# A graph-attention layer on one core: attention woven between the MLP's up-products, the softmax a cycle ahead, and the rounding residue on GpSimd

## The diff under test

The loop turn `cycle(i)` has the MLP of group i-1, the attention of group i, and now also the q, k, v products, the first scores and the first half of the softmax of group i+1. TensorE's order puts the transposes, attends and projections of graphs 0 and 1 between single up-chunks, and scores are made for two graphs at once. The softmax has a buffer for all four graphs and is normalised in place; the masked scores are formed negated with their minimum, so that the minimum is the bias of exp with scale -1 and the negation falls away. ScalarE computes one Gelu per chunk into `h_f32` and copies it, rounded, to `h_hi`; GpSimd subtracts the two in `hidden_lo` instead of VectorE. PSUM banks are dealt out anew, and three of four value copies are on ScalarE.

The core of the diff (the first and last cycles are cut):

```diff
 (TensorE)
+            def cycle(i):
+                m = i - 1
+                mlp_up(i, m, 0)
+                mlp_up(i, m, 1)
+                transpose_probs(i, 0, True)
+                mlp_up(i, m, 2)
+                wait(pe, y_ok, Y_START + m * G - 1)
+                attend(i, 0)
+                mlp_up(i, m, 3)
+                transpose_probs(i, 1, True)
+                mlp_up(i, m, 4)
+                project(i, 0)
+                mlp_up(i, m, 5)
+                attend(i, 1)
+                mlp_up(i, m, 6)
+                transpose_x(i + 1)
+                mlp_up(i, m, 7)
+                project(i, 1)
+                wait(pe, h_ok, m * FC + 6)
+                scores(i, 1)
+                q_k(i + 1, m)
+                wait(pe, qk_ok, i * 4 + 4 + 1)
+                mlp_down(m, 0, DOWN_BANKS[0])
+                transpose_probs(i, 2, True)
+                scores(i + 1, 0)
+                attend(i, 2)
+                values(i + 1, (0, 1))
+                wait(pe, y_ok, Y_START + m * G + 1)
+                mlp_down(m, 1, DOWN_BANKS[1], range(FC // 2))
+                transpose_probs(i, 3, True)
+                project(i, 2)
+                attend(i, 3)
+                values(i + 1, (2, 3))
+                project(i, 3)
+                mlp_down(m, 1, DOWN_BANKS[1], range(FC // 2, FC))
+                wait(pe, x2_ok, i * G + G)
+                mlp_down(m, 2, DOWN_BANKS[2])
+                wait(pe, max_ok, i * G * KC + G * KC + 2 * KC)
+                mlp_transpose(i)
+                wait(pe, y_ok, Y_START + m * G + 2)
+                mlp_down(m, 3, DOWN_BANKS[3])
 (ScalarE)
-                    act.activation(h_hi[:, f, nodes], ps[:, up_bank(f, half), nodes], ACT.Gelu,
-                                   bias=ff_bias[:, f:f + 1]).then_inc(h_hi_ok, 1)
+            def hidden_hi(m, f, half=None):
+                nodes = nodes_of(half)
+                wait(act, h_ok, done_before(m, FC, half) + (f + 1))
+                act.copy(h_hi[:, f, nodes], h_f32[:, f, nodes]).then_inc(h_hi_ok, 1)
+            def hidden(i, m, with_next):
+                gelu(m, 0)
+                hidden_hi(m, 0)
+                gelu(m, 1)
+                probs_T(i, 0)
+                hidden_hi(m, 1)
+                gelu(m, 2)
+                attn_hi(i, 0)
+                hidden_hi(m, 2)
+                gelu(m, 3)
+                probs_T(i, 1)
+                hidden_hi(m, 3)
 ...
 (VectorE)
-            def gelu_lo(m, meanwhile=lambda f: None, half=None):
-                nodes = nodes_of(half)
-                for f in range(FC):
-                    meanwhile(f)
-                    wait(dve, h_hi_ok, done_before(m, FC, half) + (f + 1))
-                    dve.tensor_tensor(h_lo[:, f, nodes], h_f32[:, f % 4, nodes], h_hi[:, f, nodes], ALU.subtract).then_inc(h_lo_ok, 1)
+                    last = dve.tensor_tensor_reduce(prob[:, j, h, :], ps[:, SCORES + r, at:at + P], mask[:, j, :], -1.0, 3.0e38,
+                                                    ALU.add, ALU.min, row_min[:, j, h:h + 1])
+                residual(i, 3)
+                rsqrt(1, i, 1)
+                x2_hat_b(i)
 ...
 (GpSimd)
+            def hidden_lo(m, chunks, half=None):
+                nodes = nodes_of(half)
+                for f in chunks:
+                    wait(pool, h_hi_ok, done_before(m, FC, half) + (f + 1))
+                    nc.gpsimd.tensor_tensor(h_lo[:, f, nodes], h_f32[:, f, nodes], h_hi[:, f, nodes],
+                                            ALU.subtract).then_inc(h_lo_ok, 1)
+            def tail(i):
+                normalise(i, 3, 0)
+                add_o_bias(i + 1, 0)
+                add_o_bias(i + 1, 1)
+                normalise(i, 3, 1)
+                normalise(i + 1, 0, 0)
+                add_o_bias(i + 1, 2)
+                normalise(i + 1, 0, 1)
+                add_o_bias(i + 1, 3)
+                normalise(i + 1, 1, 0)
+                normalise(i + 1, 1, 1)
+            def cycle(i):
+                m = i - 1
+                for j in range(G):
+                    add_b2(m, j)
+                hidden_lo(m, range(4))
+                ln1(i + 1)
+                hidden_lo(m, range(4, FC))
+                normalise(i, 2, 0)
+                normalise(i, 2, 1)
+                make_mask(i + 1)
+                x2_hat_a(i)
+                tail(i)
```

More of the change, by code:

```diff
@@ L36 @@
 RS_STEPS = 10
+Y_START = 5
 BANK_COLS = 512
[L40 to L45, removed]
+ATT = 7
+PT = 0
+XT = 0
+X2T = 4
+DOWN_BANKS = (6, 6, 7, 6)
+LAST_DOWN_BANKS = (6, 7, 6, 6)
+END_BANKS = (7, 6, 7, 6)
+QK_BANKS = (6, 7, 0, 1)
+V_BANKS = (0, 1, 0, 1)
+SCORES = 2
+UP_BANKS = (2, 3, 4, 5, 2, 3, 6, 6)
+END_UP_BANKS = (2, 3, 0, 1)
 def wait(eng, sem, value):
@@ L262, in transpose_x, with q_k @@
                 wait(pe, x_hat_ok, i * G + G)
-                wait(pe, max_ok, i * G * KC)
                 transpose_group(x_hat, XT, pe_xT)
-            def q_k(i, products):
-                for b in products:
+            def q_k(i, m):
+                wait(pe, xT_hi_ok, i * KC + KC)
+                for b in range(2 * KC):
                     n, c = divmod(b, KC)
                     cols = slice(c * P, (c + 1) * P)
[L271 to L274, removed]
+                    if b == 0 and m is not None:
+                        wait(pe, h_ok, m * FC + FC)
+                    if b == 1:
+                        wait(pe, x2_ok, i * G - G + 2)
+                    split_mm(ps[:, QK_BANKS[b], :],
                              [(w_hi[:, n, k, cols], w_lo[:, n, k, cols], xT_hi[:, k, :], xT_lo[:, k, :])
@@ L307, in transpose_probs, with scores @@
[L307 to L317, removed]
+            def scores(i, pair):
+                if pair == 0:
+                    wait(pe, qk_ok, i * 4 + 4)
+                    wait(pe, max_ok, i * G * KC)
+                else:
+                    wait(pe, max_ok, i * G * KC + 2 * KC)
+                for j in (2 * pair, 2 * pair + 1):
+                    rows = slice(j * P, (j + 1) * P)
+                    for c in range(KC):
+                        for r in range(R):
+                            part = slice(r * D, (r + 1) * D)
+                            at = (j % 2) * KC * P + c * P
+                            last = pe.matmul(ps[:, SCORES + r, at:at + P], qT[part, c, rows], kT[part, c, rows],
+                                             start=True, stop=True)
+                last.then_inc(pe_score, 1)
@@ L337, in project, with mlp_transpose @@
                 wait(pe, oT_lo_ok, i * G + (j + 1))
[L338 to L344, removed]
+                split_mm(ps[:, ATT, 0:H], [(oT_hi[:, k, :], oT_lo[:, k, :], w_hi[:, 3, k, :], w_lo[:, 3, k, :])
+                                           for k in range(KC)]).then_inc(pe_wo, 1)
+            def mlp_transpose(m, half=None):
                 if half != 1:
@@ L397, in last_mlp_down, with down_product @@
[L397 to L412, removed]
+            def down_product(bank, j, f):
+                rows = slice(j * P, (j + 1) * P)
+                pe.matmul(ps[:, bank, 0:H], h_hi[:, f, rows], w2_hi[:, f, :], start=(f == 0), stop=False)
+                pe.matmul(ps[:, bank, 0:H], h_hi[:, f, rows], w2_lo[:, f, :], start=False, stop=False)
+                return lambda: pe.matmul(ps[:, bank, 0:H], h_lo[:, f, rows], w2_hi[:, f, :], start=False, stop=(f == FC - 1))
@@ new lines, in mlp_down, with last_mlp_down @@
+            def mlp_down(m, j, bank, chunks=range(FC)):
+                for f in chunks:
+                    if j == 0:
+                        wait(pe, h_hi_ok, m * FC + (f + 1))
+                    lo_product = down_product(bank, j, f)
+                    if j == 0:
+                        wait(pe, h_lo_ok, m * FC + (f + 1))
+                    last = lo_product()
+                if chunks[-1] == FC - 1:
+                    last.then_inc(pe_w2, 1)
+            def last_mlp_down(m, j):
+                hidden = done_before(m, FC, j // 2)
+                if j == 0:
+                    wait(pe, x2_ok, m * G + G)
+                else:
+                    wait(pe, y_ok, Y_START + m * G + (j - 1))
+                for f in range(FC):
+                    wait(pe, h_hi_ok, hidden + (f + 1))
+                    lo_product = down_product(END_BANKS[j], j, f)
+                    wait(pe, h_lo_ok, hidden + (f + 1))
+                    last = lo_product()
@@ new lines, in last_cycle @@
+            def last_cycle():
+                i, m = NG - 1, NG - 2
+                mlp_up(i, m, 0)
+                mlp_up(i, m, 1)
+                transpose_probs(i, 0, False)
+                mlp_up(i, m, 2)
+                wait(pe, y_ok, Y_START + m * G - 1)
+                attend(i, 0)
+                mlp_up(i, m, 3)
+                transpose_probs(i, 1, False)
+                mlp_up(i, m, 4)
+                project(i, 0)
+                mlp_up(i, m, 5)
+                attend(i, 1)
+                mlp_up(i, m, 6)
```

(286 more changed lines are left out.)

430 lines of the change are left out of this document (146 added, 284 removed).

## The computation

```python
nx = _layernorm(x, ln1_g, ln1_b)
q = (nx @ Wq + bq).reshape(B, S, HEADS, HEAD_DIM)      # k, v alike
scores = jnp.einsum('bqhd,bkhd->bhqk', q, k) / np.sqrt(HEAD_DIM)
scores = jnp.where(adj_mask[:, None, :, :], scores, NEG)
attn = jax.nn.softmax(scores, axis=-1)
out = jnp.einsum('bhqk,bkhd->bqhd', attn, v).reshape(B, S, H) @ Wo + bo
x = x + out
nx = _layernorm(x, ln2_g, ln2_b)
return x + jax.nn.gelu(nx @ W1 + b1, approximate=False) @ W2 + b2
```

## Where the time went without the edit

| | us |
|---|---|
| median of 3 runs | 799.44 (798.25 to 800.53) |
| the profiled execution, time | 801.03 |
| its span in the profile | 799.2 |
| TensorE matmul busy | 751.8 (94%) |
| TensorE weight load busy | 663.0 (83%) |
| VectorE (DVE) busy | 567.9 (71%) |
| ScalarE (ACT) busy | 547.1 (68%) |
| GpSimd (POOL) busy | 366.4 (46%) |
| mean granted TensorE clock | 0.981 |

### One profiled run, no edit

How to read it: one execution, slowest core, us unless ns; L and a number is a source line. 1 busy time by engine, 2 the same in 40 slices (tenths; PEclk the granted TensorE clock), 3 DMA queues, 4 the chain that set the end, 5 groups by cost and what they waited for, 6 DMA issues and landing times.

```text
span 799.2 us, 20304 instructions
## 1 busy us (share of the span) xinstructions
PE 751.8 (94%) x6380; PEld 663.0 (83%) x6380; DVE 567.9 (71%) x2407; ACT 547.1 (68%) x1628; POOL 366.4 (46%) x380
## 2 busy tenths in 40 slices
PE   3958999999999999999999999999999999999988
PEld 3847888888888888888888888888888888888878
DVE  5376778777776777777787777778777777876663
ACT  3534958768495876849587684958768594866853
POOL 3254454535445453544545354454535445453230
PEclk9868999999999999999999999999999999999989
DMA  6101001010100001010000101000010100000000
GB/s 196 36 1 31 9 21 30 20 36 13 43 7 20 29 20 36 13 43 7 23 26 20 36 13 43 7 25 25 20 36 13 43 7 27 22 20 9 14 14 27
DMA packets 31763, 21.49 MB, mean 27 GB/s; under 512 B 12800, under 2 KB 31488, under 8 KB 31744
## 3 DMA queue, kind: packets, MB, share of 16 engines
q1 hardware_dynamic: 28656, 21.11, 8.5%
q10 hardware_dynamic: 3088, 0.14, 0.3%
HBM read 12.86 MB, written 8.39 MB: 27 GB/s over the span
## 4 chain that ended last, share of the span: by engine, by line
PE 52%; issue 15%; POOL 11%; DVE 10%; ACT 10%; DMA 1%; ACTq 0%; DVEq 0%; POOLq 0%
PE ps L250 25%; PE ps L393 11%; ACT prob L543 7%; POOL x_hat L903 7%; PE ps L320 5%; POOL prob_n L922 4%; PE ps L330 3%; DVE st L633 3%; PE ps L257 3%; PE ps L303 1%; PE ps L412 1%; DMA g2c<-in_L_gnn_ln_g 1%; DVE oT_lo L708 1%; ACT oT_hi L554 1%; ACT x2T_hi L522 1%
## 5 line engine op out<-in xcount | busy, mean ns | idle before, releaser
L922 POOL TENSOR_TENSOR prob_n<-prob,inv_sum 128x512 f32<-128x512 f32 x128 | 131.9, 1042 | 243.9 <-DVE inv_sum L700 243.9
L543 ACT ACTIVATE prob<-masked,neg_max 128x128 f32<-128x128 f32 x512 | 198.9, 393 | 7.2 <-DVE neg_max L693 7.0
L393 PE MATMUL ps<-w_hi,h_hi 128*128 128x256 f32 x480 | 141.2, 294 | 0.0
L393 PE MATMUL ps<-w_lo,h_hi 128*128 128x256 f32 x480 | 135.6, 282 | 0.0
L393 PE MATMUL ps<-w_hi,h_lo 128*128 128x256 f32 x480 | 135.4, 282 | 0.0
L903 POOL TENSOR_SCALAR x_hat<-x_in,mv,rstd 128x256 f32<-128x256 f32 x62 | 89.1, 1448 | 80.4 <-DVE rstd L665 80.4
L689 DVE CUSTOM_DVE_ANT_0 masked<-ps,mask 128x128 f32<-128x128 f32 x512 | 117.2, 285 | 7.1 <-PE ps L303 7.1
L734 DVE TENSOR_TENSOR h_lo<-h_f,h_hi 128x512 fp32r<-128x512 f32 (+1 forms) x136 | 88.6, 660 | 35.9 <-ACT h_hi L566 30.7
L250 PE MATMUL ps<-x2T_hi,w_hi 128*128 128x512 f32 (+1 forms) x272 | 104.9, 388 | 1.7 <-ACT x2T_hi L522 0.7
L250 PE MATMUL ps<-x2T_hi,w_lo 128*128 128x512 f32 (+1 forms) x272 | 103.2, 381 | 0.0
L564 ACT ACTIVATE h_f<-ps,ff_bias 128x512 f32<-128x512 f32 (+1 forms) x136 | 96.0, 706 | 4.7 <-PE ps L250 4.5
(11 more groups left out here) (94 smaller groups left out, 1652.3 us busy)
## 6 DMA issues: line engine op xcount, KB each, us to landing
x_in<-in_x SPq DMA_DIRECT2D x16, 512.0 KB, 3.6
out<-y_out SPq DMA_DIRECT2D x64, 128.0 KB, 1.7
adj_in<-in_adj SPq DMA_DIRECT2D x16, 64.0 KB, 3.2
stage_b<-in_L_gnn_W SPq DMA_DIRECT2D x1, 1024.0 KB, 9.5
stage_c<-in_L_gnn_W SPq DMA_DIRECT2D x1, 1024.0 KB, 11.1
stage_a<-in_L_gnn_Wq SPq DMA_DIRECT2D x1, 256.0 KB, 5.3
stage_a<-in_L_gnn_Wk SPq DMA_DIRECT2D x1, 256.0 KB, 7.1
stage_a<-in_L_gnn_Wv SPq DMA_DIRECT2D x1, 256.0 KB, 7.4
```

Source lines behind the costliest of these rows:

```text
L393: last = pe.matmul(ps[:, WB, 0:H], *passes[n], start=(n == 0), stop=(n == 3 * FC - 1))
L543: last = act.activation(prob[:, j % 2, h, :], masked[:, j % 2, h, :], ACT.Exp, bias=neg_max[:, j % 2, h:h + 1], accum_out=row_sum[:, j % 2 ...
L922: nc.gpsimd.tensor_tensor(prob_n[:, j % 2, hs, :], prob[:, j % 2, hs, :], inv_sum[:, j % 2, hs].unsqueeze(2).broadcast_to([P, R, S]), ALU. ...
```

## Measured

The kernel now needs 9.0% more time.

The changed kernel takes 870.12 us (868.4 to 873.51, 4 runs) against 798.85 us for the kernel before, measured beside it (797.6 to 800.53, 4 runs). The ratio is 1.0898, with a 95% interval of 1.0873 to 1.0924: 71.3 us or 9% slower. The profiled execution took 868.62 us, its span 866.8 us.

The account below looks back on a forecast made before the run. The prediction took TensorE as the bound in the steady part: a cycle of about 47.2 us against 46.5, times 14, adds 10 us, and the edges give back about 3, making 806 us, range 782 to 824.

Parts of the forecast that it names:

- TensorE sets the time in the steady part: Steady part: TensorE, 97.6% busy from 300 to 400 us, sets the time; only idle time, 2.4 us per 100, can be won.
- forecast cycle of 47.2 us: Steady loop: a cycle of about 47.2 us against 46.5, times 14 = +10 us.
- 1.1 us of visible waits: Steady cycle on TensorE: the change removes about 1.1 us of visible waits.
- the first stall: TensorE at the next group's x_hat, wanted at 13.3 to 14 us but ending at 15 to 16: 1 to 2 us.
- hidden ones: Steady cycle: some hidden waits are removed besides the visible ones, with no size of their own given.
- The wait for GpSimd's x_hat behind four residues: GpSimd must finish four residues before the next group's x_hat, so TensorE stalls 1 to 2 us a cycle.
- The wait for the second layer norm's roots: Near the cycle's end: the second layer norm's chain, about 5.3 us, under 4.3 us of down-products: about 1 us more.
- the schedule of what lies on the path: Timing within a cycle of GpSimd, ScalarE, VectorE and TensorE, giving stalls of 1 to 2 us and about 1 us.
- the sum: Whole kernel: +10 us over 14 cycles, less about 3 at the edges, makes 806 us.
- its two stalls: Per cycle on TensorE: 1 to 2 us at x_hat and about 1 us at the second layer norm.
- The residue: GpSimd gains eight tensor operations a cycle, each costing about its normalise, 1042 ns: 8.3 us on top of about 23.
- The edges: Start and end give back about 3 us: 9 us of products move into the half-idle start, against a slower end chain.

## Afterwards

### Why it was slower, and where the prediction failed

The main cause of the 71 us is the load of the next group's x. In the loop SyncE issued it behind the four stores of the finished group, and the new order put the last of those stores at the end of a cycle and the first use of the new x, VectorE's statistics, at the head of the next. In one cycle of the trace the buffer was free at 331.05 us and the load was issued at 338.96 us. VectorE sat 4.87 us there, 68.4 us over the span, with the copy that the first attend needs queued behind. With only the load put ahead of the stores the kernel took 825.17 us instead of 870.12: 45 of the 71 us. The rest are the waits for two layer norms, priced below, less what the new order gains.

Where the 45 us lay is known in part. TensorE's visible wait for that copy fell by 32 us in that run. The granted clock gives part of the rest. After the 2.5 us wait in this cycle TensorE was granted half its clock (0.65, then 0.50, so the 1.2 GHz level instead of 2.4), and 512-column products that follow each other every 0.23 us came every 0.43. Five cycles between 122 and 682 us show a clock of 0.97 or less, 9.7 us of lost clock in all (0.03 x 51 us four times, 0.07 x 51 us once); with the load early each stretch of 100 us from 100 to 700 us shows 1.00. The remaining 3 us, and 4 us by which the wait for GpSimd's x_hat grew, stay without an account.

Putting that copy ahead of the statistics and leaving the load late gave 849.99 us, with a new wait of 26.8 us one step on, where the projection needs a residue that VectorE makes after the statistics. So moving the copy alone does not win what the early load wins. How much of the new wait is the late x stays open, as VectorE waited only 14.7 us for x there. The Trainium skill, DMA: Bandwidth & Descriptors, section Anatomy of one DMA — SWDGE (gpsimd) path, says that "any semaphore wait happens on the issuing sequencer before dispatch"; for SyncE's DMAs the trace agrees, with a load that was free to go for 7.9 us behind a store that was not.

Point by point against the prediction (806 us, range 782 to 824):

- That TensorE sets the time in the steady part, so that the change can only win idle time, was right as a reading of the kernel before. With the load ahead of the stores, GpSimd's x_hat ahead of the residues and the last down-products split around the second layer norm's transposes, the kernel took 793.13 us. That is 5.4 us under the kernel before on the same chip, a cycle of 45.9 us against 46.5. The forecast cycle of 47.2 us had taken off 1.1 us of visible waits and, with the first stall at 1.5 us, about 0.7 us of hidden ones, for which no row stood; the 0.6 us is what this kernel shows of the two. It still waits 0.7 us a cycle for VectorE's x before the last attend.
- The wait for GpSimd's x_hat behind four residues, priced at 1 to 2 us a cycle, was real and well sized: 15.4 us in 14 waits, 1.1 us each. Putting x_hat first took 16.4 us from the changed kernel, and 11.6 us once the load was early.
- The wait for the second layer norm's roots, priced at about 1 us a cycle, was real and the price somewhat too small: 1.1 us is seen in a wait, and with the down-products split around the transposes 20.5 us went, 1.5 us a cycle. The price took VectorE's steps at the 0.17 us of the first layer norm's rows. In the changed kernel two of the second's took 0.45 and 0.66 us, until GpSimd's operation beside them ended; what that is worth was not tested.
- The failed step is the schedule of what lies on the path, from which the sum took its two stalls. It had GpSimd, ScalarE, VectorE and TensorE, and took x as present when the statistics came: the wait for the load stands in it at nothing, without a reason. SyncE's queue, which the diff left as it was, was not gone through. The missing term is 45 us, and without it the sum came to +7 us. The runs give 77 us for the three waits together (45 + 11.6 + 20.5), less 5.4 us of gain.
- The residue was priced at 1042 ns, by GpSimd's normalise; it takes 1.28 to 1.29 us for 512 columns, 24% more. In the new order the q and k products lie between the up-chunks and the first down-products, and no wait of TensorE for the residue itself shows in the loop; it cost what stood behind it on GpSimd, the x_hat above. In the old order, with nothing between, moving the residue alone cost 37 us: the eighth residue ended 2 us after its input, with the down-products waiting, and VectorE's root steps took up to 1.22 us instead of 0.16, so that the copy for the first attend was late as well. So what the move costs depends on what waits behind it, and on what VectorE does beside it.
- The edges were forecast to give back 3 us. By the cycles, 66 of the 71 us are the 14 turns, so the edges lost about 5 us instead; why was not tested.

### What to carry to other kernels

When work moves across the turn of a loop, go through every queue in order, the one that issues the transfers too, even if the diff does not touch it: a load behind a store inherits the store's wait. Put a load ahead of the stores whose data comes last in the cycle. And where a wait of the bottleneck engine is for a short copy, ask what that copy's engine was itself waiting for before giving the copy the blame. When work is moved to GpSimd, look at what VectorE does beside it, and not only at what waits for the result.

### What the runs showed of the hardware

- A wait can cost more than itself. TensorE waited 2.2 to 2.7 us for the copy pT in thirteen cycles between 139 and 756 us of the changed kernel. At five of these waits the granted clock fell to 0.50 for more than 3 us. It fell at one of 2.35 us (191 us) and not at one of 2.62 us (550 us), so the length of the wait alone does not tell.
- GpSimd took 1042 ns for a two-input product of 128x512 float32 whose second input is broadcast, and 1284 ns (median) for a subtraction of two full inputs written as float32r. The Trainium skill, GPSIMD Engine Reference, section 3.1 Elementwise — side-by-side cycle accounting, gives about 2.6 cycles an element for a two-input operation. At its 1.2 GHz that is an estimate of 1109 ns for 512 columns, between the two; the measurements decide.
- GpSimd and VectorE hold each other up in some operations. GpSimd's x_hat took 1470 ns a piece from 300 to 500 us before, beside VectorE's residues. It took 1226 ns in the changed kernel, and 1221 ns in the kernel before with the residues alone moved to GpSimd, though VectorE was busier there. The other way round, VectorE's 4-column root steps took up to 1.22 us instead of 0.16 beside GpSimd's residues. VectorE's copies and sums out of PSUM show no such stretch: the copy pT took 689 and 691 ns on average, before and with the residues moved.
